# Layer 3's attention: the turn of the output and its copy, moved behind the second half of the scores

## The diff under test

In layer 3 alone, TensorE turns the output behind the second half of the score products instead of ahead of it, and ScalarE copies the turned output behind the second exponential instead of ahead of it. No instruction is added or taken away, and no wait changes.

```diff
@@ ScalarE, attend_act, the branch for two banks
                     else:
                         exp_bank(0)
                         copy_max()
+                        exp_bank(1)
                         copy_o()
-                        exp_bank(1)
@@ TensorE, attend_pe
                     score_kq(0)
                     turn_max()
                     turn_heads()
-                    if l.banks == 4:
-                        score_qk(1)
-                        score_kq(1)
-                        turn_o()
-                    else:
-                        turn_o()
-                        score_qk(1)
-                        score_kq(1)
+                    score_qk(1)
+                    score_kq(1)
+                    turn_o()
                     out_product()
                     product_v()
```

## The computation

```python
qkv = h @ in_proj_w.T + in_proj_b
q, k, v = jnp.split(qkv, 3, axis=-1)
...
scores = jnp.einsum('bqhd,bkhd->bhqk', q, k) / np.sqrt(DH).astype(np.float32)
attn = jax.nn.softmax(scores, axis=-1)
o = jnp.einsum('bhqk,bkhd->bqhd', attn, v).reshape(B, N, D)
o = o @ out_proj_w.T + out_proj_b
x = x + gate[:, None, :] * o
```

## Where the time went without the edit

| what | value |
|---|---|
| time, median of 3 runs | 952.23 us (949.16 to 956.19) |
| profiled execution, its own time | 952.12 us |
| span of the profile | 950.4 us |
| granted TensorE clock, mean | 0.919 of full speed |
| TensorE busy over the span | 772.1 us (81%) |
| VectorE / ScalarE / GpSimd busy | 68% / 55% / 51% |
| TensorE / VectorE / ScalarE busy from 800 to 860 us | 49.87 / 41.78 / 36.80 us of 60 |

### One profiled run, no edit

The page is one execution under the profiler, slowest core; times in us unless marked ns, Lnnn a source line. Parts: engine busy times, 40 slices in busy tenths (PEclk is TensorE's granted clock), DMA queues, the critical chain, the costliest instruction groups (busy, mean ns, idle before and its releaser), DMA issues.

```text
span 950.4 us, 25270 instructions
## 1 busy us (share of the span) xinstructions
PE 772.1 (81%) x8558; PEld 554.0 (58%) x8558; DVE 646.3 (68%) x1770; ACT 524.7 (55%) x1139; POOL 487.8 (51%) x857
## 2 busy tenths in 40 slices
PE   4998888987757999997998748787775848888997
PEld 1566666666435777765775426555553536655675
DVE  4678978878855877775336667888865757776520
ACT  2434444343743666666556646677664746665553
POOL 7556667556850222225347632666679833334443
PEclk9998979788986999999999958999996969999899
DMA  6811111000695466621322984667420985771224
GB/s 145 236 50 50 50 42 45 12 1 8 155 264 102 84 123 111 118 51 46 67 53 62 251 189 105 105 127 138 77 55 34 251 226 125 168 157 46 63 70 116
DMA packets 63129, 99.31 MB, mean 104 GB/s; under 512 B 10202, under 2 KB 44586, under 8 KB 58410
## 3 DMA queue, kind: packets, MB, share of 16 engines
q1 hardware_dynamic: 63018, 97.86, 45.1%
HBM read 75.68 MB, written 21.15 MB: 102 GB/s over the span
## 4 chain that ended last, share of the span: by engine, by line
PE 32%; issue 17%; DVE 15%; DMA 13%; POOL 11%; SPq 6%; ACT 5%; DVEq 0%; POOLq 0%; ACTq 0%
DVE M L1429 7%; DMA TKf<-parts_k_l 6%; PE P L1950 5%; PE P L1942 4%; PE P L1799 4%; PE P L1884 3%; PE P L1772 2%; PE P L1826 2%; DMA TQf<-MT 2%; SPq L508 2%; POOL KBLK L730 2%; PE P L1677 2%; DMA parts_q_l<-Q3f 2%; SPq L492 2%; POOL Q3f L740 2%
## 5 line engine op out<-in xcount | busy, mean ns | idle before, releaser
L1429 DVE TENSOR_REDUCE M<-P 128x4 f32<-128x512 f32 x320 | 208.0, 685 | 84.5 <-PE P L1799 82.4
L1077 ACT ACTIVATE PROB<-P 128x512 f32<-128x512 f32 x320 | 182.3, 594 | 56.5 <-PE P L1826 53.2
L822 POOL COPY HID<-VALL 128x144 f32<-128x144 f32 (+3 forms) x96 | 30.2, 316 | 241.3 <-PE P L1884 241.1
L1799 PE MATMUL P<-TKf,TQf 49*128 49x128 bf16 (+2 forms) x1280 | 81.2, 231 | 34.2 <-DVE M L1429 21.5
L1884 PE MATMUL P<-PROB,HID 128*32 128x128 f32 x2560 | 92.8, 283 | 0.0
L1799 PEld LDWEIGHTS P<-TKf,TQf 49*128 49x128 bf16 (+2 forms) x1280 | 56.0, 101 | 58.0 <-DVE M L1429 29.3
L1826 PE MATMUL P<-TQf,TKf 51*128 51x128 bf16 (+2 forms) x1280 | 78.9, 224 | 11.1 <-DMA TQf<-MT 8.2
L1950 PEld LDWEIGHTS P<-W,HID 128*128 128x128 f32 x512 | 64.6, 191 | 28.7 <-issue 17.1
L1237 DVE TENSOR_SCALAR XH<-X,MV,RSTD 128x128 f32<-128x128 f32 (+1 forms) x160 | 66.6, 478 | 19.2 <-POOL RSTD L711 19.1
L740 POOL TENSOR_TENSOR Q3f<-Q3f,NM 128x640 f32<-128x640 f32 x32 | 40.7, 1272 | 72.5 <-DVE NM L1324 72.5
L1151 ACT ACTIVATE HID<-P,C 128x512 f32<-128x512 f32 x64 | 44.0, 687 | 59.6 <-PE P L1942 59.6
(11 more groups left out here) (208 smaller groups left out, 1822.5 us busy)
## 6 DMA issues: line engine op xcount, KB each, us to landing
PROB<-gate_rows SPq DMA_DIRECT2D x32, 256.0 KB, 4.3
parts_q_l<-Q3f SPq DMA_DIRECT2D x32, 192.0 KB, 3.7
parts_k_l<-K3f SPq DMA_DIRECT2D x32, 192.0 KB, 3.7
TQf<-parts_q_l SPq DMA_DIRECT2D x32, 192.0 KB
TKf<-parts_k_l SPq DMA_DIRECT2D x32, 192.0 KB
XM<-gate_rows SPq DMA_DIRECT2D x24, 256.0 KB, 5.3
TQf<-parts_q_l SPq DMA_DIRECT2D x40, 128.0 KB
TKf<-parts_k_l SPq DMA_DIRECT2D x40, 128.0 KB
```

What stands on the lines that cost most here:

```text
L1077: act.activation(PROB[:, r, l.first[j]:l.first[j] + 4, :].rearrange("p h q -> p (h q)"), bank(2 + j % 2), ACT.Exp).then_inc(ex, 1)
L1429: dve.tensor_reduce(M[:, r, l.first[j]:l.first[j] + 4], bank(qk_bank(l, st, j)).rearrange("p (h k) -> p h k", h=4), AX.X, ALU.max, negate= ...
L1799: last = pe.matmul(bank(qk_bank(l, st, j), 128 * i, 128 * i + 128), TQ[lo:lo + l.extra, r, h % 8, tok], TK[lo:lo + l.extra, r, h % 8, tok] ...
```

## On the chip

Run time went down by 0.75%.

| | before | after |
|---|---|---|
| time, median of 10 runs | 952.49 us (946.65 to 961.66) | 945.22 us (941.94 to 947.85) |
| ratio, after to before | | 0.9925 (95% interval 0.9900 to 0.9951) |
| span of the profiled execution | 950.4 us | 944.0 us |
| first to last turn of the output in layer 3 (L1857) | 784.97 to 877.84: 92.87 us | 782.45 to 871.81: 89.36 us |

What follows compares the result with a forecast made beforehand. It took TensorE's in-order queue in layer 3's attention to pace the steps: 27 x 0.35 us is +9.5, less some 4 us of load waits, net +5.5 us, giving 957.5 us, range 951.5 to 965.

Steps and rivals of the forecast that it cites:

- the out product needs that copy: Layer 3's attention: the out product needs ScalarE's copy of the output (L1097), which the change puts behind the second exponential (L1077).
- 0.35 us a step as a loss: Layer 3's attention: the out product and all behind it start about 0.35 us later per step; 27 steps give +9.5 us.
- The 0.40 us gap and its cause: Layer 3's attention: TensorE stands 0.40 us ahead of the turn, waiting for ScalarE's copy of the turned maxima (L1088).
- the turn stays 1.55 us behind the step's start: Layer 3's attention: the turn (L1857) comes where it comes now, 1.55 us from the step's first score product.
- the second scores' end near 1.7 us: Layer 3's attention: with the change the second scores end near 1.7 us from the step's first score product, today 2.30.
- the copy's end near 2.5 us: Layer 3's attention: with the change ScalarE's output copy ends near 2.5 us from the step's first score product, today 2.17.
- longer steps would give the loads of q and k more time: Layer 3's TKf loads, waited for once in four steps: longer steps absorb most of 4.2 us in five waits, some 4 us.

## Review

### Why the prediction was wrong

**The cause of the gain.** TensorE runs its queue in order, and in each step of layer 3's attention it stood 0.40 us ahead of the turn of the output, waiting for ScalarE's copy of the maxima. The second score products wait for nothing of the same step, so moved ahead of the turn they fill that gap: the step fell from 3.09 to 2.64 us. In a pair of kernels, without and with the change, whose later loads of q and k were cut to one row each, so that nothing waits for them, the stage from the first to the last turn fell by 11.7 us (89.67 to 77.98). TensorE's half of the change alone (the turn behind the second scores) gave 943.07 us against 950.43 of the kernel before beside it; ScalarE's half alone (the copy of the output behind the second exponential) gave 949.31, a ratio of 0.9995 (0.9963 to 1.0027), no change.

**The step that failed: "the out product needs that copy".** The forecast had the out product wait for the copy of the output made in the same step, which now comes behind the second exponential, and so took 0.35 us a step as a loss. But the pipeline projects batches seven steps back and turns batches six steps back: the out product uses the copy of the step before, which in the kernel after ends 1.93 us ahead of it (806.91 to 808.84). With the change it starts at 808.84, and the copy of its own step only at 809.28. The trace of the kernel before hinted at it: there the out product starts at 817.28, its weight load at 817.23, and the copy of its step, which starts at 817.03, ends at 817.31.

```profile
817.23 0.30 PEld L1868 LDWEIGHTS P<-WG,OT 128*128 128x128 f32 x2
817.28 0.44 PE L1868 MATMUL P<-WG,OT 128*128 128x128 f32 x2
```

A line that starts before its supposed source has ended does not depend on it. And with ScalarE's half of the change alone the out product ran 0.69 us ahead of the copy of its step, and no time was lost.

**What was right.** The 0.40 us gap and its cause; that with the change the turn stays 1.55 us behind the step's start (808.70 less 807.15); the second scores' end near 1.7 us (808.75 less 807.15 is 1.60); the copy's end near 2.5 us (809.55 less 807.15 is 2.40). What was wrong is which step's copy the out product needs, and with it the sign of the sum: minus 0.44 us a step, not plus 0.35.

**The loads: right mechanism, turned round.** The forecast said that longer steps would give the loads of q and k more time, and took off some 4 us for it. Steps became shorter, so the loads have less time: the last load of a group is issued two step starts ahead and takes as long as before (the five that were waited for took 4.01 to 4.47 us before, mean 4.22, and 3.77 to 4.88 after, mean 4.21). One of each, from the critical chain of the kernel before and of the kernel after:

```profile
823.84 4.19 DMA TKf<-parts_k_l
...
807.04 4.25 DMA TKf<-parts_k_l
```

In the kernel before, the step that needs this load waited 0.54 us for it and would else have started at 827.53, 3.69 us behind the load's start; in the kernel after it waited 1.48 us and would else have started at 809.86, 2.82 us behind. Two steps shorter by 0.44 us make the wait 0.88 us longer, and that is about what was measured: the mean of five waits on the matmuls went from 0.56 us (2.8 over 5) to 1.44 us (7.2 over 5). That gives back 4.4 us. The 4 us of the forecast were too much even for longer steps: they were read from the weight loads (4.2 us), while the matmuls waited 2.8 us, and the loads cost the stage before 3.2 us (92.87 us, against 89.67 with them cut short).

**A second loss that nobody forecast.** After the waits of 1.40, 1.48 and 2.10 us TensorE went on at full clock for about 2 us and then ran at a granted clock of 0.50, 1.2 GHz instead of 2.4, for some 2 us or more. The distance between two turns was then 3.97 us (799.54 to 803.51), 3.96 and 3.98 instead of 2.64, together 4.0 us; the distance behind each of them was shorter (2.55, 2.56 and 2.56), which leaves 3.7 us. The first and the third of them in the windows of the kernel after (the granted clock is the third number from the end, the DMA share the one behind it):

```profile
797.99:799.99 2.00, 2.00 (x22) 1.72 (x22) 1.29 (x2) 1.12 (x3) 0.00 (x0) 0.93 0.96 246
799.99:801.99 2.00, 2.00 (x25) 1.36 (x25) 1.04 (x6) 0.78 (x3) 0.37 (x2) 0.50 0.63 140
...
848.85:850.85 2.00, 2.00 (x22) 1.66 (x22) 1.28 (x2) 1.11 (x3) 0.00 (x0) 1.00 0.03 10
850.85:853.30 2.45, 2.45 (x28) 1.66 (x27) 1.73 (x7) 1.08 (x4) 1.13 (x3) 0.51 0.02 5
```

Behind the other two waits, of 0.94 and 1.23 us, the clock stayed at 1.00. In the kernel before the longest such wait was 0.82 us and the clock stayed at 1.00 in all five groups of four steps. With the change in place and the later loads cut to one row each, the waits and the half clock vanished together: 1.00 over 70 us. That cut takes away traffic as well, but traffic is not needed for the half clock: behind the third wait it came with a DMA share of 0.03. The values in q and k, which the cut changes too, were not separated from the waits. The Trainium skill says in "TensorE: Matmul & The Clock Gate", Part 1, that a hardware block of the clock gate "sets K/N based on how busy the PE has been recently", where K of every N pulses of TensorE's clock are let through; this trace agrees as far as it goes, with 0.50 behind the three longest waits and 1.00 without waits.

**The sum.** In the stage the shorter steps are worth 11.7 us; the longer waits took back 4.4 and the half clock 3.7, 8.1 us, close to the 8.2 by which the loads cost the stage more than before (11.4 us, 89.36 less 77.98, against 3.2). There remain 3.5 us in the profiled pair (92.87 to 89.36). The median over 10 runs moved by 7.3 us, with an interval that begins at 4.7; what of the difference between 3.5 and 7.3 is scatter ahead of the stage, and whether other executions lose less to the clock, stays open: only one execution of each kernel was profiled. The start of the stage does scatter: the kernel with ScalarE's half alone, which gained nothing, had its first turn at 780.19, 4.8 us ahead of the kernel before (784.97).

### What to carry to other kernels

Before costing a wait in a software pipeline, write down which batch the producer and the consumer handle in the same step: a copy that is used one step later can move within its step as long as it ends before that use, and independent work can then fill an in-order wait (here the step fell from 3.09 to 2.64 us). Check a supposed dependence against the trace: the consumer must start after the producer's end in every step. And multiply a gain per step by the number of steps only after asking what keeps its length when the steps shrink: a load issued a number of steps ahead then gets less time, and here that, with the half clock behind the longer waits, took back 70% (8.2 of 11.7 us). The next change to try here is to issue those loads earlier; no run shows what it gives. The Trainium skill's rule in "DMA: Bandwidth & Descriptors", section Rules for kernel authors, is to issue a DMA early and to wait on it late; this trace shows that how early it is has to be counted in us and not in steps: a load of 4.25 us that started 2.82 us ahead of its use was waited for by 1.48 us.

### What the runs showed of the hardware

Idle stretches of TensorE as short as 1.40 us, in a stage where it is otherwise busy nearly all the time, were followed by a granted clock of 0.50. In the changed kernel it came about 2 us after the wait had ended. The length of the wait alone does not decide: with TensorE's half of the change alone the clock fell soon after waits of 1.82 us (ended at 809.38) and 1.43 us (at 822.68), and did not after one of 1.51 us (at 848.14), as these windows of that kernel show:

```profile
809.38:811.00 1.62, 1.62 (x15) 1.33 (x16) 0.69 (x1) 0.74 (x2) 0.00 (x0) 0.65 1.17 286
811.00:813.00 2.00, 2.00 (x26) 1.63 (x23) 1.60 (x6) 0.77 (x2) 0.00 (x0) 0.50 0.53 88
...
822.68:824.70 2.02, 2.02 (x20) 1.79 (x21) 0.92 (x2) 0.74 (x2) 0.00 (x0) 0.71 0.78 193
824.70:826.70 2.00, 2.00 (x24) 1.36 (x23) 1.42 (x6) 0.88 (x3) 0.00 (x0) 0.50 1.03 215
...
848.14:850.00 1.86, 1.86 (x22) 1.58 (x22) 1.14 (x2) 0.74 (x2) 0.00 (x0) 1.00 0.62 163
850.00:852.00 2.00, 2.00 (x34) 1.50 (x34) 1.80 (x7) 1.71 (x5) 0.99 (x3) 1.00 0.03 8
```

What decides whether the clock falls behind such a wait was not tried.
